# A macaron block on one core: part of the second shared expert moved into the closing stage, and set-up work reordered

**Trace summary.** One profiled execution on the slowest core, in us unless ns is written; L12 is line 12 of the kernel. 1 busy time (PEld: TensorE's weight loads), 2 busy tenths in 40 slices (PEclk: granted clock), 3 DMA queues, 4 the chain that ended last, 5 costly groups with the idle time before them and its releaser, 6 DMA issues. The chain is left out here.

```text
span 1789.7 us, 26251 instructions
## 1 busy us (share of the span) xinstructions
PE 1425.0 (80%) x8158; PEld 801.8 (45%) x8158; DVE 1376.5 (77%) x2745; ACT 1101.4 (62%) x1688; POOL 935.8 (52%) x1032
## 2 busy tenths in 40 slices
PE   3888859997268899889988999888867979788850
PEld 2566537775123333333333333333325656566640
DVE  4877958886378888888888888888827876799953
ACT  4645427775047777777777777777655555576640
POOL 2766732222555554567654774543215760377775
PEclk9888979999569999999999999999976989899985
DMA  6411247885211110111111101111010120677737
GB/s 223 162 42 41 68 138 246 261 254 189 66 53 49 52 44 12 51 59 61 53 52 49 59 24 49 51 48 47 10 43 31 47 94 1 203 240 235 233 126 286
DMA packets 76458, 181.25 MB, mean 101 GB/s; under 512 B 19776, under 2 KB 21408, under 8 KB 76000
## 3 DMA queue, kind: packets, MB, share of 16 engines
q1 hardware_dynamic: 49376, 137.09, 23.1%
q0 software_dynamic: 21376, 37.03, 6.4%
q10 hardware_dynamic: 5568, 5.45, 0.9%
HBM read 105.03 MB, written 55.30 MB: 90 GB/s over the span
## 5 line engine op out<-in xcount | busy, mean ns | idle before, releaser
L1917 DVE TENSOR_REDUCE attn_neg_max<-attn_p_score 128x2 f32<-128x1024 f32 x512 | 623.4, 1222 | 120.9 <-PE attn_p_score L1572 116.3
L1723 ACT ACTIVATE attn_exps<-attn_p_score 128x1024 f32<-128x1024 f32 x512 | 521.7, 1025 | 217.5 <-PE attn_p_score L1558 215.5
L1572 PE MATMUL attn_p_score<-k_pack,q_pack 32*128 32x512 f32 x1024 | 261.7, 510 | 47.7 <-ACT attn_exps L1723 23.9
L1589 PE MATMUL attn_p_o<-attn_exps,values 128*32 128x512 f32 x2048 | 277.8, 614 | 8.5 <-ACT attn_o_raw L1729 3.3
L730 POOL DMA_INDIRECT rows<-send_rows,queue_slots x208 | 216.5, 1041 | 89.1 <-issue 60.3
L1558 PE MATMUL attn_p_score<-q_pack,k_pack 32*128 32x512 f32 x1024 | 255.4, 504 | 2.4 <-DVE attn_neg_max L1917 2.4
L1558 PEld LDWEIGHTS attn_p_score<-q_pack,k_pack 32*128 32x128 f32 x1024 | 95.3, 184 | 266.5 <-issue 235.2
L1331 POOL DMA_INDIRECT results<-own_y,own_to_row x156 | 155.8, 999 | 69.2 <-issue 44.8
L323 POOL DMA_INDIRECT attn_both<-results,queue_found_at x128 | 127.0, 992 | 43.2 <-issue 34.1
L1823 POOL DMA_DIRECT2D q_pack<-attn_max_rows x128 | 79.0, 618 | 125.7 <-ACT attn_max_rows L1717 121.4
L1572 PEld LDWEIGHTS attn_p_score<-k_pack,q_pack 32*128 32x128 f32 x1024 | 96.5, 187 | 98.1 <-ACT attn_exps L1723 73.8
(11 more groups left out here) (363 smaller groups left out, 3213.7 us busy)
## 6 DMA issues: line engine op xcount, KB each, us to landing
own_own<-own_weights SPq DMA_DIRECT2D x78, 640.0 KB, 4.3
own_rows<-rows SPq DMA_DIRECT2D x78, 264.0 KB, 3.5
results<-own_y SPq DMA_DIRECT2D x39, 256.0 KB, 4.7
q_pack<-attn_q_high SPq DMA_DIRECT2D x32, 256.0 KB
k_pack<-attn_k_high SPq DMA_DIRECT2D x32, 256.0 KB
sum_both<-results SPq DMA_DIRECT2D x16, 512.0 KB, 11.2
own_weights<-weights_pack SPq DMA_DIRECT2D x1, 5120.0 KB, 16.7
rows<-in_pad SPq DMA_DIRECT2D x16, 264.0 KB, 3.8
```

Source lines behind the costliest of these rows:

```text
L1572: last = nc.tensor.matmul(score_bank("max", b, n)[:, j % 2, :], pack["q"][b.par][rows, g, t * P:(t + 1) * P], pack["k"][b.par][rows, g, :] ...
L1589: last = nc.tensor.matmul(p_o[h * COLS:(h + 1) * COLS, :], values[b.par][:, t, g * QUAD + h, :], exps[(2 * u + h // 2) % len(exps)][:, h % ...
L1723: nc.scalar.activation(exps[n % len(exps)][:], score_bank("exp", b, n)[:], ACT.Exp, scale=inv_sqrt)\
L1917: V.tensor_reduce(neg_max[g % 2][:, j:j + 2, t], score_bank("max", b, n)[:], AX.X, ALU.max, negate=True).then_inc(max_read, 1)
```

**Timings so far.**

| | before |
|---|---|
| time, median of 3 runs | 1797.81 us (1794.47 to 1805.53) |
| profiled execution: time, span | 1791.54 us, 1789.7 us |
| busy: PE, DVE, ACT, POOL | 1425.0, 1376.5, 1101.4, 935.8 us |
| granted TensorE clock, mean | 0.914 |

**Computes.**

```python
x = x + 0.5 * ffn(layernorm(x))      # first feed-forward
x = x + attention(layernorm(x))      # 16 heads of 8
x = x + 0.5 * ffn(layernorm(x))      # second feed-forward, same weights

def ffn(x):                          # x: 16 x 512 tokens of 128, float32
    scores = softmax(x @ gate_w.T)                    # 8 experts
    w, i = top_k(scores, 2); w = w / w.sum() * 2.5
    y = sum over the two chosen experts: w * (silu(x @ w_gate[e]) * (x @ w_up[e])) @ w_down[e]   # inner size 176
    return y + (silu(x @ sw_gate) * (x @ sw_up)) @ sw_down   # shared expert, inner size 352
```

**Modification.**

- `send2`: the order of pairs is 0, 3, 4, 5, 6, 7, 1, 2 (before 3, 4, 5, 6, 7, 0, 1, 2). The routed pairs begin at place `FIRST = 1`. Shared tiles are done for the first six places only (`SHARED = NPAIR - LATE`); the last two pairs, 1 and 2, are still normalised, turned and split, but into the buffers of `Kept`, which live on. The positions of found rows, which nobody reads after `send2`, are no longer computed there.
- Closing stage: `finish` takes the place of `collect`. The four kept batches' shared tiles run there on TensorE, ScalarE and VectorE; VectorE adds one of the twelve other batches' results after each tile, and the four kept batches' results come last. All stores are issued by SyncE.
- Set-up: of the small loads that ScalarE's queue issued, three tables and the nine attention loads are now issued by SyncE behind the loads of x; nobody waits for tables before they are read. The expert weights are loaded behind three pairs of x, not two; the statistics of pairs 1 and 2 stand ahead of VectorE's loop in `send1`.
- `own1`: the eight fills of attention's buffers are done by GpSimd, one behind each of the first blocks' subtractions, not by VectorE ahead of its first one.

```diff
+LATE = 2
...
             sp.dma_start(to, of).then_inc(self.x_parts[k // 2], 16)
-            if k == 3:
+            if k == 5:
...
+    def load_later(self, sp):
+        w, dram = self.w, self.dram
+        for dst, name in ((w.full_blocks, "full_blocks"), (w.up_to, "up_to"), (w.block_no, "block_no")):
+            sp.dma_start(dst[:], dram[name]).then_inc(self.blocks_loaded, 16)
+        sp.dma_start(self.wq[:], dram["wq_t"]).then_inc(self.attn_loaded, 16)
...
-        for dst, name in ((w.token, "token"), (w.region, "region"), (w.full_blocks, "full_blocks"), (w.up_to, "up_to"),
-                          (w.block_no, "block_no")):
+        for dst, name in ((w.token, "token"), (w.region, "region")):
             act.dma_start(dst[:], dram[name]).then_inc(self.table_loaded, 16)
-        act.dma_start(self.wq[:], dram["wq_t"]).then_inc(self.attn_loaded, 16)
...
-        act.wait_ge(self.table_loaded, 16 * 5)
...
         dve.wait_ge(self.consts_loaded, 16 * 4)
-        dve.wait_ge(self.table_loaded, 16 * 5)
...
-        order = tuple(range(NPAIR)) if sent is None else tuple(range(NSENT, NPAIR)) + tuple(range(NSENT))
+        order = tuple(range(NPAIR)) if sent is None else (0,) + tuple(range(NSENT, NPAIR)) + tuple(range(1, NSENT))
         ROUTED = NPAIR if sent is None else NPAIR - NSENT
-        BEGUN = 0 if sent is None else 1
+        BEGUN = FIRST = 0 if sent is None else 1
+        SHARED = NPAIR if sent is None else NPAIR - LATE
...
+        high_of = lambda j: kept.high[j - SHARED] if j >= SHARED else xt_high[j % 3]
+        low_of = lambda j: kept.low[j - SHARED] if j >= SHARED else xt_low[j % 3]
...
-        TILES_ALL = NB * STILES
-        shared_pair = lambda j: 0 <= j < NPAIR
-        routed_pair = lambda j: 0 <= j < ROUTED
+        TILES_ALL = 2 * SHARED * STILES
+        shared_pair = lambda j: 0 <= j < SHARED
+        turned_pair = lambda j: 0 <= j < NPAIR
+        routed_pair = lambda j: FIRST <= j < FIRST + ROUTED
...
-            for j in range(-2, NPAIR + 1):
+            for j in range(-2, SHARED + 1):
...
-                    if s == 3 and shared_pair(j + 2):
+                    if s == 3 and turned_pair(j + 2):
                         turn_x(2 * j + 4)
...
-                    if (j, s) == (ROUTED - 1, 1):
+                    if (j, s) == (FIRST + ROUTED - 1, 1):
                         block_table()
...
             if start:
+                norm(0)
+                shift(0)
                 start.masks(dve)
+                norm(1)
+                norm(2)
...
+                norm(FIRST)
+                shift(FIRST)
...
                 nc.gpsimd.tensor_tensor(low[i % 2][:], hidden[i % 2][:], high[i % 2][:].bitcast(F32), ALU.subtract)\
                     .then_inc(low_ready, 1)
+                if 0 <= i - 2 < len(fills):
+                    buffer, value = fills[i - 2]
+                    nc.gpsimd.memset(buffer, value).then_inc(filled, 1)
...
-            for buffer, value in fills:
-                V.memset(buffer, value).then_inc(filled, 1)
...
+def finish(nc, name, w, mid, queue, kept, dst):
...
+            for i in range(RING):
+                load(i)
+            for i in range(NB):
+                if i + RING < NB:
+                    load(i + RING)
+                sp.wait_ge(out_ready, i + 1)
+                sp.dma_start(dst_b[order[i]], x_of(order[i])).then_inc(stored, 16)
...
+            for n in range(TILES_ALL + LAG + 1):
+                if n < TILES_ALL:
+                    gate_up(n)
+                if 0 <= n - LAG < TILES_ALL:
+                    down(n - LAG)
+                if n >= STILES + LAG and n % STILES == LAG:
+                    turn_y(n // STILES - 1)
...
+            def result(i):
+                dve.wait_ge(added, i + 1)
+                if i >= len(early):
+                    dve.wait_ge(mid_ready, i - len(early) + 1)
+                here = x_of(order[i])
+                V.tensor_tensor(here, total[i % 2][:], here, ALU.add).then_inc(out_ready, 1)
...
+            for n in range(TILES_ALL + LAG + 1):
+                if n < TILES_ALL:
+                    m = swidth(n % STILES)
+                    dve.wait_ge(silu_ready, n + 1)
+                    dve.wait_ge(up_ready, n + 1)
+                    need(dve, low_ready, n - 1)
+                    V.tensor_tensor(hidden[n % 2][0:m, :], silu[n % 2][0:m, :], p_up[n % 2][0:m, :], ALU.mult)\
+                        .then_inc(gated_ready, 1)
...
+                if n >= STILES + LAG and n % STILES == LAG:
+                    add_shared(n // STILES - 1)
+                if 0 <= n - 2 < len(early):
+                    result(n - 2)
+            for i in range(len(early), NB):
+                result(i)
...
-            dispatch(nc, "send2", w, stream, queues[1], sent=sent)
+            dispatch(nc, "send2", w, stream, queues[1], sent=sent, kept=kept)
             experts(nc, "own2", w, queues[1])
-        collect(nc, "sum2", stream, queues[1], y)
+        finish(nc, "sum2", w, stream, queues[1], kept, y)
```

More of the change, by code:

```diff
@@ L176, in shared_ready, with tables_loaded, all_tables @@
         pe.wait_ge(self.low_done, self.OWN)
+    def tables_loaded(self, eng):
+        eng.wait_ge(self.table_loaded, 16 * 2)
+    def all_tables(self, dve):
+        dve.wait_ge(self.blocks_loaded, 16 * 3)
     def x_loaded(self, dve, j):
@@ L453, in __init__, with dispatch @@
         self.so_far = sb("so_far", [P, E], BF16)
-def dispatch(nc, name, w, mid, queue, start=None, sent=None):
+def dispatch(nc, name, w, mid, queue, start=None, sent=None, kept=None):
     LAG, AHEAD = 2, 3
@@ L479, in dispatch @@
         batch_of = lambda k: 2 * order[k // 2] + k % 2
-        shifts_until = lambda j: j + 1 if sent is None else 1 if j == 0 else min(j + 2, ROUTED + 1)
-        uses_of = lambda i, until: len([j for j in range(min(until, ROUTED)) if j % XRING == i])
+        shifts_until = lambda j: j + 1 if sent is None else j + 1 if routed_pair(j) else 1
+        uses_of = lambda i, until: len([j for j in range(FIRST, min(until, FIRST + ROUTED)) if j % XRING == i])
         rows = ring(sb, "rows", XRING, [P, NT2, RW])
@@ L524, in _ @@
                 start.load(sp)
+                start.load_later(sp)
             sp.dma_start(queue.rows[E * CAP:E * CAP + SPARE * BLK, :], queue.pad[E * BLK:(E + SPARE) * BLK, :]).then_inc(padded, 16)
@@ L533, in _ @@
             for i in range(XRING):
-                need(sp, scattered[i], SCATTERS * 16 * uses_of(i, ROUTED))
+                need(sp, scattered[i], SCATTERS * 16 * uses_of(i, NPAIR))
             if start:
@@ L548, in gate_up @@
                 m, cols = swidth(f), slice(f * P, f * P + swidth(f))
-                high, low = xt_high[j % 3][:, k % 2, :], xt_low[j % 3][:, k % 2, :]
+                high, low = high_of(j)[:, k % 2, :], low_of(j)[:, k % 2, :]
                 pe.wait_ge(xt_low_ready, k + 1)
@@ L580, in logits @@
                 pe.wait_ge(xt_copied, 2 * j + 2)
-                need(pe, rows_ready, j)
+                need(pe, rows_ready, j - FIRST)
                 for t in range(NT2):
@@ L588, in rank @@
             def rank(j):
-                pe.wait_ge(chosen_ready, j + 1)
-                need(pe, so_far_ready, j + 1 - BEGUN)
+                pe.wait_ge(chosen_ready, j + 1 - FIRST)
+                need(pe, so_far_ready, j + 1 - FIRST - BEGUN)
                 ones = g.chosen[:].rearrange("p t e -> p (t e)")
@@ L619, in _ @@
                         turn_y(2 * j - 1)
-                    if s == 3 and shared_pair(j + 2):
+                    if s == 3 and turned_pair(j + 2):
                         turn_x(2 * j + 4)
-                    if s == 4 and shared_pair(j + 2):
+                    if s == 4 and turned_pair(j + 2):
                         turn_x(2 * j + 5)
@@ L661, in name_rows @@
             def name_rows(j):
+                if start and j == 0:
+                    start.tables_loaded(act)
                 nc.scalar.activation(rows[j % XRING][:, :, D], w.token[:, order[j] * NT2:(order[j] + 1) * NT2], ACT.Copy)\
@@ L666, in xt_copy @@
                 act.wait_ge(x_turned, k + 1)
-                need(act, logits_ready, min(k // 2 - 1, ROUTED))
+                need(act, logits_ready, min(k // 2 - 1 - FIRST, ROUTED))
                 need(act, xt_low_ready, k - 3)
@@ L691, in _ @@
                         high_tile(n - 1)
-                    if s == 0 and shared_pair(j + 2):
+                    if s == 0 and turned_pair(j + 2):
                         norm_apply(2 * j + 4)
@@ L695, in _ @@
                         tanh(j + 1)
-                    if s == 1 and shared_pair(j + 2):
+                    if s == 1 and turned_pair(j + 2):
                         norm_apply(2 * j + 5)
@@ L720, in _ @@
                 start.clear(pool)
-            for j in range(min(AHEAD, ROUTED)):
+            for j in range(FIRST, FIRST + AHEAD):
                 root(j)
-            for j in range(ROUTED):
-                if j > 0 and j + AHEAD - 1 < ROUTED:
```

(113 more changed lines are left out.)

70 lines of the change are left out of this document (44 added, 26 removed).

**Effect.** Change in run time: -2.7%.

| | before | after |
|---|---|---|
| time, median | 1801.67 us (1794.47 to 1805.80) | 1750.14 us (1748.18 to 1756.86) |
| profiled execution: time, span | 1791.54 us, 1789.7 us | 1749.63 us, 1747.9 us |
| granted TensorE clock, mean | 0.914 | 0.923 |

The median of the kernel before now counts a fourth run, of 1805.80 us. The ratio of the times is 0.9725, with a 95% interval of 0.9679 to 0.977.

What follows compares the result with a forecast made beforehand. No single engine was taken to bound the dispatch stage behind attention: GpSimd's scatters and VectorE's routing hand over to one another. Savings of 33 + 9 + 6 - 11 = 37 us gave 1760 us, range 1742 to 1779.

Steps and rivals of the forecast that it cites:

- A pair without routing is worth 14.5 us, and the sent pair fills the lead before the first scatter: Dispatch behind attention: two pairs without routing removed at 14.5 us each; the sent pair, first, fills 25 us before the scatters.
- Every routed pair takes about 26 us, so the stage saves 33 us: Dispatch behind attention: four routed pairs at about 26 us each; the stage falls from 193.3 to 160 us, 33 us saved.
- The end of the scatters keeps 3 us: End of dispatch behind attention: the last scatters end close to the tiles' end and keep about 3 us of the saving.
- Set-up gives 9 us: Set-up: ScalarE's first normalisation, at 19.41 released by the last small table, no longer waits for it; 9 us saved.
- Attention's fills, taken from VectorE to GpSimd, give 6 us: First expert stage: VectorE's eight fills hold its first subtraction until 254.32; on GpSimd they leave the path, 6 us saved.
- The closing stage loses 11 us: Closing stage: twelve tiles at about 2.6 us, a slow start and late results lengthen it from 34.8 to about 46 us.
- The way to slower: Closing stage doubles, tiles and results waiting in VectorE's order, scatters eating the dispatch saving: about 1820 us; chance of slower 0.04.

Runs made afterwards that it cites:

- the first comparison: The changed kernel against the kernel before, both unedited: median 1750.14 us against 1801.67 us, ratio 0.9725.
- the second: The changed kernel, unchanged, measured again for a second trace against the kernel before on the same chip: 1755.30 us against 1796.08 us, ratio 0.9757.

**Why the prediction was right, and which terms were off.**

The main cause: the dispatch stage behind attention fell from 193.5 to 154.8 us, by two effects that were measured apart. Doing the shared expert's tiles of two pairs in the closing stage instead takes 29.2 us out of it (164.3 us with the old order of pairs kept); starting with the already sent pair, whose tiles fill the time before the first scatter, takes 14.6 us out (178.9 us with all tiles kept in the stage). The two together save 5.1 us less than their sum. Set-up gave another 10.2 us and the moved fills of attention's buffers 5.2; the closing stage took 10.8 back. That is 43.3 us; the traces of the two kernels differ by 41.8, since the stages that the change leaves alone were 1.5 us longer.

- *A pair without routing is worth 14.5 us, and the sent pair fills the lead before the first scatter.* Right. Two such pairs were worth 29.2 us. The sent pair's tiles began 11 us after the stage (12 forecast), and the first scatter came at 33.9 us (34 forecast), later than the 25.6 us of before: the order pays 8 us at the front and gets a whole pair back at the end.
- *Every routed pair takes about 26 us, so the stage saves 33 us.* This term was mis-sized. Only the first pairs were spaced so, by 25.3 and 25.6 us, with GpSimd waiting for VectorE's routing; from the third routed pair on GpSimd waited no more, its scatters set the pace at 21.1 us for a pair, and 93 us instead of 104 lay between the first scatter and the last pair's first one (1347.55 to 1440.77). The 26 us had been read from one pair at the start of the stage and carried to all, though the trace of the kernel before had 94.6 us there (1353.88 to 1448.48).
- *The end of the scatters keeps 3 us.* Too small. From the last pair's first scatter to the stage's end it took 27.7 us instead of 21.5; 5.2 of them are a wait between the last tile's end and the next stage, which began 6.84 us after the last scatter's issue ended (1461.74 to 1468.58). The last scatter's landing and the padding stores explain little of it: SyncE, which waits for both, had done so 4.5 us before the stage ended and then waited for the other engines. What held the engines' joining in these 4.5 us stays open. The two misses, 10.8 us too long and 6.2 too short, partly cancel, which is luck, and leave 38.7 us saved.
- *Set-up gives 9 us.* Right: the first normalisation started 10.0 us earlier, and the stage ended 10.2 us earlier. With the old loads, waits and order of statistics put back it lasted 240.9 us again.
- *Attention's fills, taken from VectorE to GpSimd, give 6 us.* Right in kind: the first gate matmul of the expert stage came 6.5 us earlier after the stage's start. By the end of the expert stage about 5 us were left (five traces with the fills on GpSimd have a mean of 238.0 us, three with them on VectorE 242.8).
- *The closing stage loses 11 us.* Right: 10.8 us, and without the tiles it took 34.5 us, though one queue then still issued all loads and stores. The pace of 2.6 us for a tile and a result was right as well (2.64 measured in the mean), but part of it has a reason the forecast did not name: VectorE's subtractions mostly end only behind GpSimd's adds and take 1126 ns in the mean, against 689 in the dispatch stage.
- *The way to slower, tiles and results holding each other up with TensorE at the low clock, so that the closing stage doubles.* It did not come: the stage grew from 34.8 to 45.6 us. TensorE's granted clock was 0.52 in the first 3.7 us of the closing stage, so nearly all of that at the lower level of 1.2 GHz, and 0.94 in the 35 us behind it.

The time itself came out 10 us below the forecast in the first comparison and 5 us below it in the second (1755.30 us). Of this, 4.8 us are the trace difference of 41.8 us against the forecast 37; the rest is of the size by which the first expert stage and attention differ between executions of the same code, 1083.4 to 1093.1 us in five traces.

**What to carry to other kernels.**

When a stage begins with a chain that leaves the wide engines idle, put work there that needs no part of that chain, and read from the trace how much later the chain's own first result comes: here a whole pair of 14.6 us fitted in and the first scatter came 8 us later. Work moved into a transfer-bound stage can be paid at the pace of the engine that handles each transfer's result, here VectorE with 2.64 us for a tile and a result, so count that engine's instructions and not the transfers alone. Before you carry a period from one pair to all, look at its releaser in the later pairs: here it changed from the routing to the scatters, in the kernel before too (94.6 us from the first pair's first scatter to the fifth's, not four times 26.3).

**What the runs showed of the hardware.**

In the closing stage nine of twelve VectorE subtractions with both operands in SBUF started while a GpSimd add ran, and ended about 0.55 us after it; two of them took 1.17 and 1.47 us, where one without such an add took 0.68. In two other cases the subtraction kept its 0.68 us and the GpSimd add, 1.3 to 1.7 us elsewhere, took 2.80 and 2.81. A VectorE product with one operand in PSUM, beside the same add, takes its usual 0.69 us. The Trainium skill, page "SBUF — State Buffer", section "SBUF: two separate sides", has it that the two engines share a pair of ports under an exclusive lock, which a VectorE instruction with two SBUF inputs needs against a GpSimd instruction that reads SBUF. This case's trace agrees, with the 1126 ns of the subtractions against the 679 ns of the products in the closing stage.
